# Last attention of a fused transformer kernel: small matmuls in fp32 on both halves of TensorE's rows, and another spacing of the steps beside the score units

**Profiler page.** How to read it: one execution, slowest core, us unless ns; L and a number is a source line. 1 busy time by engine, 2 the same in 40 slices (tenths; PEclk the granted TensorE clock), 3 DMA queues, 4 the chain that set the end, 5 groups by cost and what they waited for, 6 DMA issues and landing times. The chain is left out here.

```text
span 12783.9 us, 168299 instructions
## 1 busy us (share of the span) xinstructions
PE 8638.3 (68%) x56014; PEld 5163.9 (40%) x56090; DVE 8980.0 (70%) x17020; ACT 6530.5 (51%) x11464; POOL 4490.4 (35%) x7575
## 2 busy tenths in 40 slices
PE   4655643454454454467999999955558898986887
PEld 4545532333343343233444444444534444443333
DVE  5766635888898888546666666646667887886665
ACT  0100013888888888413555555521137777774444
POOL 6777712665565555441000000011102222222333
PEclk8878855555555555557999999965569998997988
DMA  3333300000000000132111212111111111111433
GB/s 90 96 96 98 95 19 5 3 3 4 3 3 3 4 3 2 44 88 46 37 37 37 38 38 38 35 32 34 33 26 38 40 37 37 38 37 42 81 76 76
DMA packets 510825, 509.66 MB, mean 40 GB/s; under 512 B 340081, under 2 KB 402199, under 8 KB 507623
## 3 DMA queue, kind: packets, MB, share of 16 engines
q1 hardware_dynamic: 460743, 365.85, 13.0%
q0 software_dynamic: 49312, 134.45, 3.6%
HBM read 347.07 MB, written 83.80 MB: 34 GB/s over the span
## 5 line engine op out<-in xcount | busy, mean ns | idle before, releaser
L1259 ACT ACTIVATE cs_junk_a<-cs_s,cs_cand 128x1056 bf16<-128x1056 f32 (+1 forms) x1888 | 2190.8, 1161 | 315.8 <-POOL cs_cand L1243 238.3
L1965 ACT ACTIVATE ds_pt<-ds_ps 128x512 f32<-128x512 f32 (+2 forms) x2624 | 1418.4, 567 | 1084.4 <-PE ds_ps L1884 704.3
L1754 DVE TENSOR_REDUCE ds_mx<-ds_ps 128x2 f32<-128x1024 f32 (+3 forms) x1536 | 1423.2, 955 | 656.8 <-PE ds_ps L1723 481.4
L2751 ACT ACTIVATE es_ex<-es_sc,es_nmax 128x1056 bf16<-128x1056 f32 (+1 forms) x1152 | 1347.4, 1171 | 584.8 <-DVE es_sc L2784 584.5
L2784 DVE TENSOR_SCALAR_CACHE_REDUCE es_sc<-es_ps_s,es_tmin 128x1024 f32<-128x1024 f32 (+1 forms) x1152 | 1436.2, 1278 | 253.1 <-PE es_ps_s L2896 247.1
L362 POOL DMA_INDIRECT as_g<-in_fmap,as_idx x1024 | 1204.1, 1176 | 433.1 <-issue 309.0
L2896 PE MATMUL es_ps_s<-es_qt,es_kt 64*128 64x512 f32 (+1 forms) x4608 | 1313.0, 661 | 6.2 <-PEq L54 4.7
L1880 PE MATMUL ds_ps<-ds_q,ds_ky 99*128 99x512 bf16 (+4 forms) x5376 | 1024.1, 269 | 153.2 <-issue 103.8
L1158 DVE SCALAR_TENSOR_TENSOR cs_junk_p<-cs_s,cs_cand,cs_marks 128x1056 f32<-128x1056 f32 x832 | 1061.2, 1312 | 0.0
L1076 PE MATMUL cs_ps_s<-cs_eye,cs_s 128*128 128x128 f32 (+1 forms) x1296 | 290.2, 404 | 968.3 <-ACT cs_s L1067 968.3
L1720 PE MATMUL ds_ps<-ds_ky,ds_q 96*128 96x512 bf16 (+3 forms) x3072 | 847.0, 338 | 91.4 <-DVE ds_mx L1754 40.0
(11 more groups left out here) (519 smaller groups left out, 18569.0 us busy)
## 6 DMA issues: line engine op xcount, KB each, us to landing
fs_gb_all<-gates_t SPq DMA_DIRECT2D x96, 704.0 KB, 10.4
ds_q<-qk SPq DMA_DIRECT2D x384, 132.0 KB, 3.5
es_qt<-es_qt SPq DMA_DIRECT2D x128, 264.0 KB, 3.9
es_kt<-es_kt SPq DMA_DIRECT2D x128, 264.0 KB, 4.6
attended<-ds_ot SPq DMA_DIRECT2D x256, 70.1 KB
hs_ot<-attended SPq DMA_DIRECT2D x64, 280.5 KB
as_gq<-in_a_qfeat SPq DMA_DIRECT2D x16, 1024.0 KB
as_g<-in_fmap,as_idx POOLq DMA_INDIRECT x1024, 2.8
```

The source lines that it names most:

```text
L1259: act.activation(junk_a[0:n, t - LONE], s[0:n, of, t], ACT.Sign, bias=cand[0:n, of, t:t + 1], scale=-1.0, accum_out=cnt[0:n, of, t:t + 1]) ...
L1754: dve.reduce_max(mx[:, t, c, 2 * pair:2 * pair + 2], ps1[:, u % 2, :, 0:wide], axis=AX).then_inc(s_p1k, 1)
L1965: act.activation(pt[0:m, u % NP, 0:wide], ps2[0:m, u % 2, 0:wide], ACT.Exp).then_inc(s_e, 1)
L2751: act.activation(ex[0:n, u % 2], sc[0:n, hh, t], ACT.Exp, bias=nmax[0:n, t, h:h + 1], scale=-1.0, accum_out=z[0:n, t, h:h + 1]).then_inc(s ...
```

**Starting point.**

| what | before |
|---|---|
| time, median of 3 runs (lowest, highest) | 12781.28 us (12776.89, 12786.76) |
| time of the profiled execution | 12785.83 us |
| its span | 12783.9 us |
| TensorE matmul busy | 8638.3 us (68%) |
| VectorE busy | 8980.0 us (70%) |
| ScalarE busy | 6530.5 us (51%) |
| scores (L2896), TensorE busy | 1313.0 us |
| scores kept (L2784), VectorE busy | 1436.2 us |
| exponentials (L2751), ScalarE busy | 1347.4 us |

**Task.**

```python
h = h + _L1_attn_ref(_layernorm(h, axis=-1), L1_attn_Wqkv, L1_attn_bqkv, L1_attn_W0, L1_attn_b0)
...
def _L1_attn_ref(x, Wqkv, bqkv, W0, b0):
    ...
    qkv = x @ Wqkv + bqkv
    q, k, v = jnp.reshape(qkv, (3, b, n, d, h))
    score = jnp.einsum('bnqh,btqh->bnth', q, k) * d ** (-0.5)
    attn = jax.nn.softmax(score, axis=1)
    av = jnp.einsum('bnnh,bnqh->bnqh', attn, v)
    out = av.reshape(b, n, d * h) @ W0 + b0
    return out
```

**Modification.** Weights and turned rows of the last attention are kept in fp32 instead of in bf16 parts. A projection is one fp32 matmul for the queries on rows 0 to 63 and one for the keys on rows 64 to 127, into the two banks of `ps_p`, in one step. The values are two fp32 matmuls of 256 columns on the two halves of the rows, and their bias two bf16 matmuls of 256 columns. The last columns alternate between the halves of the rows, so that they also read the swapped copies of queries and keys, and VectorE keeps them in two operations of one bank each. VectorE copies a turned group once instead of splitting it in five operations; the splitting of the weights before the first batch is gone. The steps move to other units, two units apart, and the diagonals come in three parts. Before each step TensorE waits until all that was put into `ps_p` before is emptied.

```diff
@@ -2366,9 +2366,9 @@
     with ExitStack() as ctx:
         k = Space(nc, ctx, "e")
-        w_qk = k.sb("w_qk", [2 * C, 2, 3 * HEADS * C], BF16)
+        w_qk = k.sb("w_qk", [2 * C, 3 * HEADS * C])
         b_qk = k.sb("b_qk", [128, 3, 4])
-        w_v0 = k.sb("w_v0", [2 * C, 2, 3 * HEADS * C], BF16)
+        w_v0 = k.sb("w_v0", [2 * C, 3 * HEADS * C])
         b_v0 = k.sb("b_v0", [2 * 32 + 1, 3 * HEADS * C], BF16)
         ones = k.sb("ones", [2 * 32 + 1, 128], BF16)
         bias0 = k.sb("bias0", [128, C])
@@ -2381,8 +2381,7 @@
         mu = k.sb("mu", [128, NT])
         var = k.sb("var", [128, NT])
         std = k.sb("std", [128, NT])
-        xt = k.sb("xt", [2 * C, 2, 3, 3, PART], BF16)
-        rest = k.sb("rest", [2 * C, PART])
+        xt = k.sb("xt", [2 * C, 2, 3, PART])
         qt = k.sb("qt", [128, 2, 2, SEQ])
         kt = k.sb("kt", [128, 2, 2, SEQ])
         prod = k.sb("prod", [128, 2, SEQ])
...
@@ -2477,20 +2476,16 @@
                 @block.vector
                 def _(dve):
                     chain = Chain(dve, s_chain)
-                    dve.wait_ge(s_w, 112)
                     chain(dve.memset(b_v0[:], 0.0))
-                    split_weights(dve, chain, w_qkf[:], w_mid[:], w_qk[:])
                     dve.wait_ge(s_mv, 1)
-                    chain(dve.tensor_copy(w_qkf[:], wide[:, 0:3].rearrange("p j n -> p (j n)")))
-                    split_weights(dve, chain, w_qkf[:], w_mid[:], w_v0[:])
-                    b = w_qkf[0:65]
-                    chain(dve.tensor_copy(b, wide[0:65, 3:6].rearrange("p j n -> p (j n)")))
+                    chain(dve.tensor_copy(w_v0[:], wide[:, 0:3].rearrange("p j n -> p (j n)")))
+                    chain(dve.tensor_copy(b_f[:], wide[0:65, 3:6].rearrange("p j n -> p (j n)")))
                     for part in range(3):
                         row = slice(32 * part, 32 * part + 1)
-                        chain(dve.tensor_copy(w_mid[0:65], b))
-                        chain(dve.tensor_copy(b_v0[row], w_mid[row]))
+                        chain(dve.tensor_copy(b_mid[:], b_f[:]))
+                        chain(dve.tensor_copy(b_v0[row], b_mid[row]))
                         if part < 2:
-                            chain(dve.tensor_tensor(b, b, w_mid[0:65], ALU.subtract))
+                            chain(dve.tensor_tensor(b_f[:], b_f[:], b_mid[:], ALU.subtract))
             k.rewind()
         sc = k.sb("sc", [128, 2, NT, SEQ])
@@ -2498,19 +2493,15 @@
         units = [(p, hh, t) for p in range(4) for hh in range(2) for t in range(NT)]
         PER = 2 * NT
-        QUERIES_AT = (1, 6, 11)
-        KEYS_AT = (2, 7, 12)
+        PROJECT_AT = (0, 2, 6)
         SECOND_AT = 4
         NEXT_AT = 16
-        DIAGONAL_AT = 14
+        DIAGONAL_AT = (10, 12, 14)
         LAST = 2 * 512
-        VALUES_AT = (0, 5, 10, 15, 18, 23, 28, 33, 36)
-        TURN_AT = (41, 46, 51)
-        NORM_AT = 22
-        def sooner(at, u):
-            return sum(a < u for a in at)
+        SPREAD = HEADS * C // 2
+        VALUES_AT = (8, 10, 12, 14, 26, 28, 30, 32, 44)
+        TURN_AT = (46, 48, 50)
+        NORM_AT = 16
         def load(sp, b):
             for g in range(3):
@@ -2570,28 +2561,17 @@
         def keep_turned(dve, chain, to, g):
             dve.wait_ge(s_tr, g + 1)
-            split_moving(dve, chain, ps_p[:, 1, 0:PART], xt[:, to, g], rest[:], s_xt)
-        def project_queries(pe, of, p, n, j):
-            if n >= 1:
-                pe.wait_ge(s_qt, n)
+            dve.tensor_copy(xt[:, to, g], ps_p[:, 1, 0:PART]).then_inc(s_xt, 1)
+        def project(pe, of, p, j):
             at = HEADS * C * j + 128 * p
-            for a, (mine, theirs) in enumerate(PASSES):
-                last = pe.matmul(ps_p[:, 0, 0:PART], w_qk[:, theirs, at:at + 128], xt[:, of, 0, mine], start=a == 0, stop=a == 2)
-            last.then_inc(s_pq, 1)
-        def project_keys(pe, of, p, n, j):
-            if n >= 1:
-                pe.wait_ge(s_kt, n)
-            at = HEADS * C * j + 128 * p
-            for a, (mine, theirs) in enumerate(PASSES):
-                last = pe.matmul(ps_p[:, 1, 0:PART], w_qk[:, theirs, at:at + 128], xt[:, of, 1, mine], start=a == 0, stop=a == 2)
-            last.then_inc(s_pk, 1)
+            for g, done in ((0, s_pq), (1, s_pk)):
+                rows = slice(C * g, C * g + C)
+                pe.matmul(ps_p[:, g, 0:PART], w_qk[rows, at:at + 128], xt[rows, of, g], start=True, stop=True).then_inc(done, 1)
         def keep_queries(act, p, n, j):
             act.wait_ge(s_pq, n + 1)
...
@@ -2620,35 +2600,47 @@
         def last_columns(pe, p, hh):
-            rows = slice(C * hh, C * hh + C)
             for t in range(NT):
-                last = pe.matmul(ps_p[0:WID[t % 3], 0, TAIL * t:TAIL * t + TAIL], kt[rows, p % 2, 0, row_tile(t)],
-                                 qt[rows, p % 2, 0, LAST:SEQ], start=True, stop=True)
-            last.then_inc(s_tp, 1)
+                side = t % 2
+                rows, copy = slice(C * side, C * side + C), 0 if side == hh else 1
+                at = TAIL * (t // 2)
+                last = pe.matmul(ps_p[0:WID[t % 3], side, at:at + TAIL], kt[rows, p % 2, copy, row_tile(t)],
+                                 qt[rows, p % 2, copy, LAST:SEQ], start=True, stop=True)
+                if t >= NT - 2:
+                    last.then_inc(s_tp, 1)
         def keep_last(dve, hh, n):
-            dve.wait_ge(s_tp, n + 1)
-            dve.tensor_scalar(sc[:, hh, :, LAST:SEQ], ps_p[:, 0, 0:NT * TAIL].rearrange("p (t s) -> p t s", t=NT), -0.125, None, ALU.mult).then_inc(s_tl, 1)
-            dve.wait_ge(s_tl, 2 * n + 1)
+            dve.wait_ge(s_tp, 2 * (n + 1))
+            for side in range(2):
+                tiles = (NT + 1 - side) // 2
+                dve.tensor_scalar(sc[:, hh, side::2, LAST:SEQ], ps_p[:, side, 0:tiles * TAIL].rearrange("p (t s) -> p t s", t=tiles),
+                                  -0.125, None, ALU.mult).then_inc(s_tl, 1)
+            dve.wait_ge(s_tl, 3 * n + 2)
             dve.tensor_reduce(tmin[:, hh], sc[:, hh, :, LAST:SEQ], axis=AX, op=ALU.min).then_inc(s_tl, 1)
         def values(pe, of, t):
             n = WID[t % 3]
             if t >= 1:
                 pe.wait_ge(s_ya, t)
-            cols = slice(HEADS * C * (t // 3), HEADS * C * (t // 3 + 1))
-            for a, (mine, theirs) in enumerate(PASSES):
-                pe.matmul(ps_p[0:n, 1, :], xt[:, of, 2, mine, 128 * (t % 3):128 * (t % 3) + n], w_v0[:, theirs, cols], start=a == 0, stop=False)
-            pe.matmul(ps_p[0:n, 1, :], ones[:, 0:n], b_v0[:, cols], start=False, stop=True).then_inc(s_y, 1)
+            cols = HEADS * C * (t // 3)
+            for side in range(2):
+                rows = slice(C * side, C * side + C)
+                pe.matmul(ps_p[0:n, side, 0:SPREAD], xt[rows, of, 2, 128 * (t % 3):128 * (t % 3) + n],
+                          w_v0[rows, cols + SPREAD * side:cols + SPREAD * (side + 1)], start=True, stop=False)
+            for side in range(2):
+                pe.matmul(ps_p[0:n, side, 0:SPREAD], ones[:, 0:n], b_v0[:, cols + SPREAD * side:cols + SPREAD * (side + 1)],
+                          start=False, stop=True).then_inc(s_y, 1)
         def weigh(dve, t):
             n = WID[t % 3]
-            dve.wait_ge(s_y, t + 1)
+            dve.wait_ge(s_y, 2 * (t + 1))
             if t >= 2:
                 dve.wait_ge(s_sum, t - 1)
-            dve.tensor_tensor(ya[0:n, t % 2], ps_p[0:n, 1, :].rearrange("p (h c) -> p h c", h=HEADS),
-                              spread(attn[0:n, t], [n, HEADS, C]), ALU.mult).then_inc(s_ya, 1)
+            four = [n, 2, HEADS // 2, C]
+            weight = attn[0:n, t].rearrange("p (a h) -> p a h", a=2).unsqueeze(3).to_broadcast(four)
+            dve.tensor_tensor(ya[0:n, t % 2].rearrange("p (a h) c -> p a h c", a=2),
+                              ps_p[0:n, :, 0:SPREAD].rearrange("p a (h c) -> p a h c", c=C), weight, ALU.mult).then_inc(s_ya, 1)
         def add_bias(pool, chain):
             pool.wait_ge(s_res, 32)
...
@@ -2713,6 +2708,12 @@
             def projected(p):
                 return (of, p + 1) if p < 3 else (to, 0) if more else None
+            steps = [(PER * p + at, p, j) for p in range(4 if more else 3) for j, at in enumerate(PROJECT_AT)]
+            def kept_at(u):
+                return [i for i, (at, _, _) in enumerate(steps) if max(at - 2, 0) == u]
             with nc.Block() as block:
                 @block.sync
@@ -2732,17 +2733,14 @@
                     for u, (p, hh, t) in enumerate(units):
                         n = WID[t % 3]
                         h = 2 * p + hh
-                        if projected(p):
-                            if u % PER == QUERIES_AT[0] and p >= 1:
-                                act.wait_ge(s_s, PER * p)
-                                act.wait_ge(s_prod, p)
-                            if u % PER in QUERIES_AT:
-                                j = QUERIES_AT.index(u % PER)
```

(115 more changed lines are left out.)

**Predicted.** The prediction took TensorE to bound the last attention on average. It took 9 us a batch over 16 batches, 144 us, plus about 10 before the first batch: 12,781 less 154, about 12,630 us, range 12,550 to 12,720.

**After the run.** The edit saved 2.3% of the run time.

The kernel after takes 12489.57 us (median of 4 runs, 12485.84 to 12505.71) against 12784.02 us before in the same session: 0.9772 of the time, 95% interval 0.9755 to 0.9789, 294 us less. The forecast was 154 us less, 12,630 us with a range of 12,550 to 12,720. The direction was right and the size about half of the measured one.

The account below looks back on a forecast made before the run.

Parts of the forecast that it names:

- the terms come to some 14.6 us a batch, of which 9 are gained: Last attention, per batch: not all savings are gained, since VectorE needs 79% of 138 us and batches start drained; 9 us taken.
- spreading the diagonals: Diagonals in thirds take part of VectorE's waits for scores in each batch: 1 us beyond the other terms.
- TensorE bounds the stage: Mid last attention, TensorE is busy 91%, VectorE 79%, ScalarE 71%, so TensorE bounds it on average; VectorE runs unpaused in places.
- projections save 5.4 us a batch: Queries and keys projected together in about 0.65 us, 12 times, 7.8 us a batch instead of 13.2: 5.4 us less.
- values 1.8: Value steps on TensorE: an estimated 0.2 us less each, nine times a batch, 1.8 us.
- last columns 2.4: 32-column records look tied to weight loads; alternating halves counted as 0.3 us less, eight times a batch: 2.4 us.
- VectorE sheds some 5 us a batch: VectorE drops four of five operations on each turned group, near 0.53 us for one: some 5 us a batch.
- the last columns in two parts: Keeping the last columns in two parts costs VectorE about 1 us a batch, set against its savings.
- waiting until both banks are emptied: Strongest opposing case: 0.7 us at some 36 steps, 25 us a batch, kernel about 13,030 us; chance of slower 0.07.
- The splitting of weights left out: Before the first batch, dropping the splitting of weights adds about 10 us of gain.

**Why the gain was nearly twice the forecast.**

**Measured outcome and main cause.** The change took 294 us, 12784 to 12490 us, which is 18.1 us in each batch where the forecast took 9. The main cause is a pair of things that only work together: TensorE and VectorE have less to do, and TensorE no longer stands before the small PSUM tile until ScalarE and VectorE have emptied it. With the matmuls and the splitting put back (new order, old bf16 parts) the kernel took 12706 us: the new order with earlier keeping is worth 79 us by itself, 5.6 us a batch, and the lesser work the other 216 us, 12.4 a batch. With the order and the late keeping put back (new matmuls) it took 12806 us, 22 us more than before: in the old order the lesser work brings nothing. With nothing but the moment at which ScalarE and VectorE keep results put back, TensorE's instructions untouched, it took 12689 us, 200 us more than the kernel after; the same earlier keeping put into the kernel before gained 64 us (12717 us).

**The forecast said: the terms come to some 14.6 us a batch, of which 9 are gained.** This is a step that failed. The terms were 9.6 us for TensorE, 5 less 1 for VectorE and 1 for the waits; the sum was cut because VectorE needs most of the batch itself and each batch starts drained. Measured are 12.4 us a batch for the work, where these terms had 13.6, and 5.6 for the waits. The time of TensorE and that of VectorE nearly added up: put back singly, VectorE's splitting cost 124 us (12614 us) and the last columns on one half 104 us (12594 us), and all old matmuls with the splitting 216. VectorE sets the pace in most of a batch of the kernel after: TensorE's weight loads for scores waited for it 232 us in 13 batches, against 59 before. And where VectorE reads the last columns at once, TensorE's time for them shows on VectorE as well.

**The forecast said: spreading the diagonals is worth 1 us a batch beyond the rest.** This is the term that was most too small. The new order with earlier keeping, all old matmuls left in, made a batch 5.6 us shorter, and VectorE's idle time fell by 5.1 us. Before, ScalarE kept a projection at the unit of its step, behind exponentials and, once a batch, behind two table loads of 1.28 us. TensorE stood before the next step until then, its lead of three units ran out, and VectorE waited up to 4.26 us. The wait was in the profile before: 15 us a batch of VectorE waiting for scores. The forecast had that number, and gave it away as one that the change would hardly touch, without asking what TensorE itself had waited for.

**The forecast said: TensorE bounds the stage, so the gain is what its steps lose.** For the kernel before this holds in the main, but it was read too simply. TensorE was busy 91% of a stretch, and part of that was work at a lowered clock. Once in each batch it waited 2.7 us before a diagonal, and its granted clock was 0.57 to 0.75 in the 5 us that followed; the slowest diagonals took 3.0 us instead of 1.98. With the keeping alone moved in the kernel before, the mean granted clock was 0.96 instead of 0.91, and the same matmuls kept TensorE busy 121.8 us a batch instead of 124.7. A busy share counts such time as work. Once the work is less, VectorE takes over the pace, and the gain is no longer what TensorE's steps lose.

**The forecast said: projections save 5.4 us a batch, values 1.8, last columns 2.4.** The sum of 9.6 us is somewhat under what the traces show, some 11.4, and that near only because two errors point opposite ways. A joint fp32 projection takes 0.66 us where nothing else holds TensorE, as forecast (0.65), so 12 of them save 5.3 us; in the kernel after much of this does not show, because the scores behind it wait for VectorE, and the median step there is 0.87 us. A value step takes 0.96 us against 0.97 and saves nothing. The last columns were held to be tied to their weight loads: alternating the halves, a set takes 1.17 us instead of 1.93, 6.1 us a batch, where 2.4 were counted. Weight loads for one half of the rows do run beside the matmuls of the other. The Trainium skill, "TensorE: Matmul & The Clock Gate", section on packing small matmuls, says that a weight load overlaps a matmul under way only when the row group differs; the trace agrees: seventeen 32-column records span 1.08 us when they alternate between the halves and 1.84 us when they do not.

**The forecast said: VectorE sheds some 5 us a batch, against about 1 us for the last columns in two parts.** The first is right: the turned groups take 4.9 us a batch less. The two parts cost 0.5 us. In all VectorE was busy 111.3 us a batch before and 104.8 after, 6.6 less, more than the net 4 of the forecast; the rest was not traced further.

**The forecast said: waiting until both banks are emptied could cost 25 us a batch.** In the new order it does not: results are kept one or two units before the unit of the step, and TensorE's matmuls waited for ScalarE's keeping only 12.2 us in 13 batches (its weight loads, which run ahead of them, 84 us). In the old order the kernel with the new waiting rule made VectorE idle 33.5 us a batch against 27.3 before, but some of that came from the last columns, for which TensorE waited 64.2 us in 13 batches until the swapped copies had landed. No run has the new rule without the new matmuls in the old order, so what the rule alone costs there is not shown. Nor does the price use the right count: the kernel after has 44 such steps a batch, with the diagonals in thirds, where the forecast took 36.

**Before the first batch.** The splitting of weights left out was put at 10 us. From the end of the stage before to the first query-key product the traces have 88.8 us before and 80.8 after, 8 us.

**What stays open.** Nothing was run with the fp32 projections alone. All bf16 matmuls and the splitting put back together cost 216 us, while splitting and last columns put back singly cost 124 and 104, so little seems to be left for projections and values; that is a subtraction, and such effects need not add. The waiting rule for both banks was never changed by itself, so the 200 us of late keeping in the kernel after may hold a part that late keeping did not cost in the kernel before. Nor was the spacing of two units separated from the places of the diagonals: the step from late keeping in the new order to the old order, 12689 to 12806 us, holds both, and the longer wait for the swapped copies.

**What to carry to other kernels.**

When an engine waits for scores and their maker is "busy 91%", follow the maker's own pauses to the engine that empties its buffer: the place at which that engine reads the buffer, in its own instruction order, can be worth as much as the work saved: moving the reads one or two units was worth 200 us in the kernel after and 64 us in the kernel before. Shortening work and removing waits should be forecast together, since each alone only hands the path to the other: 64 or 79 us from waits alone, none from the matmuls in the old order, 294 from both. And before a step is timed by the start of the next one, look whether that next one waited for something else: 0.86 us read in this way was 0.66 us of step. The set of 32-column matmuls here gained 0.76 us from alternating halves of the rows.

**What was not expected of the hardware.**

- Eighteen 32-column fp32 records with their weight loads on alternating halves of the rows take 1.17 us against 1.93 us on one half. The loads did not get shorter (187 ns against 188 in the median), but seventeen of them span 1.00 us where sixteen spanned 1.73 us, so they run beside other work more than before.
- A pause of TensorE of 2.75 us, in a stretch in which it was busy 2.27 of 5 us, was followed by a granted clock of 0.57 and 0.74 in the next two stretches of 5 us, and a diagonal of 3.00 us instead of 1.98. All 13 pauses of this kind were followed by 5 us at a granted clock of 0.57 to 0.75.
- An fp32 step of 352 columns on both halves takes 0.66 us to the next step where that one has a free buffer, and 512 columns on both halves take 0.93 us: 0.71 of the time for 0.69 of the columns.
